# Gelu as a fused table function, or from Square and Tanh with two VectorE passes

## What was changed

gelu(x) = 0.5 x (1 + tanh(c (x + a x^3))). Before, ScalarE computed it in one pass (Gelu_apprx_tanh). After, ScalarE squares x into hx; VectorE forms (hx + 1/a) * x; ScalarE takes Tanh with the scale c a; VectorE forms (hx + 1) * x; and the factor 0.5 goes into the product with up. The orders of ScalarE's and VectorE's programs within a pair are changed; TensorE's and GpSimd's code is as before, and still waits for h_gelu and h_prod.

```diff
--- before.py
+++ after.py
@@ -44,6 +44,7 @@
 B11, B21, B22, T1, T2, T3, T4 = range(OPS)
 C11, C22, C21, C12 = range(4)
 LN_EPS, RMS_EPS = 1e-5, 1e-6
+GELU_C, GELU_A = 0.7978845608028654, 0.044715
 RSQRT_SEED = 1597463007.0
 GATE, UP, DOWN = range(UNITS)
 LN2_ROWS = (0, 8, 14, 16)
@@ -222,6 +223,9 @@
         x1t_ps, x1t_hi, x1t_lo = sem("x1t_ps"), sem("x1t_hi"), sem("x1t_lo")
         g_ps, g_copy, g_sum = sem("g_ps"), sem("g_copy"), sem("g_sum")
         u_ps, u_copy, u_sum = sem("u_ps"), sem("u_copy"), sem("u_sum")
+        h_sq = [sem(f"h_sq{n}") for n in range(4)]
+        h_arg = [sem(f"h_arg{n}") for n in range(4)]
+        h_tanh = [sem(f"h_tanh{n}") for n in range(4)]
         h_gelu = [sem(f"h_gelu{n}") for n in range(4)]
         h_prod = [sem(f"h_prod{n}") for n in range(4)]
         h_hi = [sem(f"h_hi{n}") for n in range(4)]
@@ -492,8 +496,12 @@
             def copy(dst, src, signal):
                 A(dst, src[:], ACT.Copy).then_inc(signal, 1)
 
-            def gelu_of(n, src):
-                A(hx[n][:], src[:], ACT.Gelu_apprx_tanh).then_inc(h_gelu[n], 1)
+            def square_of(n, src, pair):
+                A(hx[n][:], src[:], ACT.Square).then_inc(h_sq[n], 1)
+
+            def tanh_of(n, pair):
+                act.wait_ge(h_arg[n], pair + 1)
+                A(hx[n][:], hx[n][:], ACT.Tanh, scale=GELU_C * GELU_A).then_inc(h_tanh[n], 1)
 
             def high_of(n, pair):
                 act.wait_ge(h_prod[n], pair + 1)
@@ -523,49 +531,53 @@
                     high_of(C21, P_ - 1)
                 if p == 1 and not ready:
                     down_hi(3 * q + DOWN, 1)
-                act.wait_ge(g_sum, 3 * P_ + 1)
-                gelu_of(C11, GB)
                 act.wait_ge(g_ps, 7 * P_ + 3)
                 wait(act, u_sum, 3 * P_)
                 copy(cxb[:], GA, g_copy)
+                act.wait_ge(g_sum, 3 * P_ + 1)
+                square_of(C11, GB, P_)
                 if first:
                     ot_hi_(TILES - 1)
+                act.wait_ge(g_ps, 7 * P_ + 5)
+                wait(act, h_lo[C22], P_)
+                copy(hx[C22][:], GA, g_copy)
                 if p == 0 and not ready:
                     act.wait_ge(u_ps, 14 * q)
                     for piece in range(2):
                         wide_hi(3 * q + UP, 2 * q + UP, wuh, piece)
                 if not first:
                     high_of(C12, P_ - 1)
-                act.wait_ge(g_ps, 7 * P_ + 5)
-                wait(act, h_lo[C22], P_)
-                copy(hx[C22][:], GA, g_copy)
                 act.wait_ge(g_sum, 3 * P_ + 2)
-                gelu_of(C22, cxa)
+                square_of(C22, cxa, P_)
                 act.wait_ge(g_ps, 7 * P_ + 6)
                 wait(act, h_lo[C21], P_)
-                gelu_of(C21, GA)
+                square_of(C21, GA, P_)
                 x1(16, 17)
+                tanh_of(C21, P_)
+                tanh_of(C22, P_)
                 if p == 1 and not last:
                     act.wait_ge(g_ps, 7 * P_ + 7)
                     wide_hi(3 * q + 3 + GATE, 2 * q + 2 + GATE, wgh, 0)
+                tanh_of(C11, P_)
+                if p == 1 and not last:
+                    wide_hi(3 * q + 3 + GATE, 2 * q + 2 + GATE, wgh, 1)
                 act.wait_ge(g_sum, 3 * P_ + 3)
                 wait(act, h_lo[C12], P_)
-                gelu_of(C12, GC)
-                if p == 1 and not last:
-                    wide_hi(3 * q + 3 + GATE, 2 * q + 2 + GATE, wgh, 1)
+                square_of(C12, GC, P_)
                 x1(18, 19)
                 act.wait_ge(u_ps, 7 * P_ + 1)
                 act.wait_ge(h_gelu[C22], P_ + 1)
                 copy(cxa[:], UA, u_copy)
                 x1(20, 21)
+                act.wait_ge(u_ps, 7 * P_ + 3)
+                copy(cxb[:], UA, u_copy)
                 wait(act, y_ps, 8 * P_ - 4)
                 high_of(C11, P_)
-                act.wait_ge(u_ps, 7 * P_ + 3)
-                copy(cxb[:], UA, u_copy)
                 x1(22, 23, 24, 25)
                 act.wait_ge(u_ps, 7 * P_ + 5)
                 act.wait_ge(u_sum, 3 * P_ + 1)
                 copy(cxa[:], UA, u_copy)
+                tanh_of(C12, P_)
                 x1(26, 27, 28, 29, 30, 31)
 
             blocks(act, pair)
@@ -898,9 +910,21 @@
             def total(dst, a, b, signal):
                 V.tensor_tensor(dst, a[:], b, ALU.add).then_inc(signal, 1)
 
+            def arg(n, src, pair):
+                dve.wait_ge(h_sq[n], pair + 1)
+                V.scalar_tensor_tensor(out=hx[n][:], in0=hx[n][:], scalar=1.0 / GELU_A,
+                                       in1=src[:], op0=ALU.add, op1=ALU.mult
+                                       ).then_inc(h_arg[n], 1)
+
+            def gelu(n, src, pair):
+                dve.wait_ge(h_tanh[n], pair + 1)
+                V.scalar_tensor_tensor(out=hx[n][:], in0=hx[n][:], scalar=1.0, in1=src[:],
+                                       op0=ALU.add, op1=ALU.mult).then_inc(h_gelu[n], 1)
+
             def prod(n, src, pair):
                 dve.wait_ge(h_gelu[n], pair + 1)
-                V.tensor_tensor(hx[n][:], hx[n][:], src[:], ALU.mult).then_inc(h_prod[n], 1)
+                V.scalar_tensor_tensor(out=hx[n][:], in0=hx[n][:], scalar=0.5, in1=src[:],
+                                       op0=ALU.mult, op1=ALU.mult).then_inc(h_prod[n], 1)
 
             def low_of(n, pair):
                 dve.wait_ge(h_hi[n], pair + 1)
@@ -941,56 +965,68 @@
                 if not done:
                     up_22(P_ - 1)
                     up_21(P_ - 1)
+                if not first:
+                    low_of(C22, P_ - 1)
                 dve.wait_ge(g_ps, 7 * P_ + 2)
                 dve.wait_ge(g_copy, 3 * P_ + 1)
                 total(GB[:], GB, hx[C11][:], g_sum)
                 if not first:
-                    low_of(C22, P_ - 1)
                     up_12(P_ - 1)
-                    low_of(C21, P_ - 1)
                     dve.wait_ge(u_sum, 3 * P_)
                     prod(C12, UC, P_ - 1)
-                    low_of(C12, P_ - 1)
+                    low_of(C21, P_ - 1)
                 if first:
                     ot_lo_(TILES - 1)
+                if p == 0 and not ready:
+                    unit_bits(3 * q + DOWN)
                 if p == 1 and ready:
                     unit_bits(UNITS + GATE)
+                dve.wait_ge(g_copy, 3 * P_ + 3)
+                total(cxa[:], GC, hx[C22][:], g_sum)
                 if p == 1 and not last:
                     unit_scale(3 * q + 3 + GATE)
-                dve.wait_ge(g_copy, 3 * P_ + 3)
-                total(cxa[:], GC, hx[C22][:], g_sum)
+                y(0)
+                if not first:
+                    low_of(C12, P_ - 1)
+                arg(C22, cxa, P_)
+                y(1)
+                arg(C21, GA, P_)
+                y(2)
                 if first:
                     add_x1(TILES - 1)
                     stats2(2)
-                y(0)
-                y(1)
+                x1(16, 17)
+                arg(C11, GB, P_)
+                gelu(C22, cxa, P_)
                 dve.wait_ge(g_ps, 7 * P_ + 7)
                 total(GC[:], GC, cxb[:], g_sum)
-                x1(16, 17, 18, 19)
-                y(2)
                 y(3)
-                if p == 0 and not ready:
-                    unit_bits(3 * q + DOWN)
+                gelu(C21, GA, P_)
                 y(4)
+                x1(18, 19)
+                arg(C12, GC, P_)
                 if p == 0 and not ready:
                     unit_scale(3 * q + DOWN)
+                x1(20, 21)
                 dve.wait_ge(u_ps, 7 * P_ + 2)
                 dve.wait_ge(u_copy, 3 * P_ + 1)
                 total(UB[:], UB, cxa[:], u_sum)
-                x1(20, 21)
+                gelu(C11, GB, P_)
+                if p == 1 and not last:
+                    unit_bits(3 * q + 3 + UP)
+                y(5)
                 dve.wait_ge(u_sum, 3 * P_ + 1)
                 prod(C11, UB, P_)
-                y(5)
-                low_of(C11, P_)
-                if p == 1 and not last:
-                    unit_bits(3 * q + 3 + UP)
-                y(6)
                 if p == 0 and not ready and not last:
                     unit_bits(3 * q + 3 + GATE)
                 if p == 1 and not last:
                     unit_scale(3 * q + 3 + UP)
+                y(6)
+                low_of(C11, P_)
                 y(7)
-                x1(22, 23, 24, 25, 26, 27)
+                x1(22, 23, 24, 25)
+                gelu(C12, GC, P_)
+                x1(26, 27)
                 if first:
                     up_22(0)
                     up_21(0)
```

## What the kernel has to compute

```python
gate = jnp.einsum('th,nh->tn', xt, Wg)
up = jnp.einsum('th,nh->tn', xt, Wu)
gelu = jnp.tanh(0.7978845608028654 * (gate + 0.044715 * gate ** 3)) * gate * 0.5 + gate * 0.5
inter = gelu * up
out = jnp.einsum('tn,hn->th', inter, Wd)
...
x = x + _L0_ffn_ref(_layernorm(x, axis=-1), ...)
```

## Baseline

| | |
|---|---|
| device time, median of 3 runs | 1329.19 us (1327.29 to 1329.35) |
| the profiled execution: time, span | 1329.35 us, 1327.3 us |
| TensorE (PE) busy | 1289.1 us, 97% |
| VectorE (DVE) busy | 963.1 us, 73% |
| ScalarE (ACT) busy | 475.6 us, 36% |
| GpSimd (POOL) busy | 438.3 us, 33% |
| chain that ended last, by engine | PE 89%, DVE 8%, issue 2%, ACT 1% |

### One profiled run, no edit

The page is one execution under the profiler, slowest core; times in us unless marked ns, Lnnn a source line. Parts: engine busy times, 40 slices in busy tenths (PEclk is TensorE's granted clock), DMA queues, the critical chain, the costliest instruction groups (busy, mean ns, idle before and its releaser), DMA issues.

```text
span 1327.3 us, 19595 instructions
## 1 busy us (share of the span) xinstructions
PE 1289.1 (97%) x6796; PEld 1059.7 (80%) x6796; DVE 963.1 (73%) x1650; ACT 475.6 (36%) x798; POOL 438.3 (33%) x360
## 2 busy tenths in 40 slices
PE   8899999998899999999999999999999999999998
PEld 5678777887678888888888888888888888888887
DVE  7798988889666676667676677667676676767665
ACT  5333333333443333333333333333333333333331
POOL 2333554465433223232413223232413222232410
PEclk9899999998999999999999999999999999999999
DMA  9000000000010110100010110100010100100003
GB/s 318 8 2 9 18 9 1 1 2 0 1 33 17 32 32 24 31 24 24 24 32 16 32 32 24 32 24 24 24 32 16 32 31 18 38 24 24 24 9 119
DMA packets 21774, 40.17 MB, mean 30 GB/s; under 512 B 2660, under 2 KB 2916, under 8 KB 21604
## 3 DMA queue, kind: packets, MB, share of 16 engines
q1 hardware_dynamic: 21060, 39.47, 9.3%
q10 hardware_dynamic: 672, 0.13, 0.0%
HBM read 35.40 MB, written 4.19 MB: 30 GB/s over the span
## 4 chain that ended last, share of the span: by engine, by line
PE 89%; DVE 8%; issue 2%; ACT 1%; POOL 0%; DVEq 0%; ACTq 0%
PE bank L1303 15%; PE bank L1306 15%; PE bank L1305 15%; PE bank L1161 12%; PE bank L1163 12%; PE bank L1162 12%; PE bank L1175 2%; PE bank L1251 1%; PE bank L1268 1%; PE bank L1408 1%; DVE nt_t L596 1%; PE bank L1258 1%; PE bank L1291 1%; DVE xol L800 1%; DVE nt_v L592 0%
## 5 line engine op out<-in xcount | busy, mean ns | idle before, releaser
L891 DVE TENSOR_TENSOR acc<-acc,bank 128x512 f32<-128x512 f32 x248 | 169.4, 683 | 129.2 <-PE bank L1163 129.2
L1161 PE MATMUL bank<-wdh,hh 128*128 128x512 f32 x512 | 199.3, 389 | 0.0
L1163 PE MATMUL bank<-wdh,hl 128*128 128x512 f32 x512 | 199.2, 389 | 0.0
L1162 PE MATMUL bank<-wdl,hh 128*128 128x512 f32 x512 | 199.2, 389 | 0.0
L1303 PE MATMUL bank<-xoh,wgh 128*128 128x512 f32 x448 | 176.6, 394 | 3.7 <-DVE xol L800 2.4
L1303 PE MATMUL bank<-xoh,wuh 128*128 128x512 f32 x448 | 175.4, 392 | 0.7 <-ACT cxa L493 0.7
L1305 PE MATMUL bank<-xol,wgh 128*128 128x512 f32 x448 | 175.1, 391 | 0.0
L1306 PE MATMUL bank<-xoh,wgl 128*128 128x512 f32 x448 | 175.0, 391 | 0.0
L1306 PE MATMUL bank<-xoh,wul 128*128 128x512 f32 x448 | 174.8, 390 | 0.0
L1305 PE MATMUL bank<-xol,wuh 128*128 128x512 f32 x448 | 174.5, 390 | 0.0
L907 DVE TENSOR_TENSOR hl<-hx,hh 128x512 fp32r<-128x512 f32 x128 | 114.3, 893 | 52.1 <-ACT hh L500 51.7
(11 more groups left out here) (157 smaller groups left out, 2364.1 us busy)
## 6 DMA issues: line engine op xcount, KB each, us to landing
stg<-packed_dram SPq DMA_DIRECT2D x48, 256.0 KB, 2.6
stg<-scales_dram SPq DMA_DIRECT2D x48, 256.0 KB
out_dram<-acc SPq DMA_DIRECT2D x16, 256.0 KB, 2.0
acc<-x_dram SPq DMA_DIRECT2D x3, 1024.0 KB, 14.5
w_in<-wq_dram SPq DMA_DIRECT2D x2, 512.0 KB, 5.2
w_in<-wk_dram SPq DMA_DIRECT2D x2, 512.0 KB, 7.1
w_in<-wv_dram SPq DMA_DIRECT2D x2, 512.0 KB, 9.0
w_in<-wo_dram SPq DMA_DIRECT2D x2, 512.0 KB, 11.2
```

The costliest lines, as they stand in the source:

```text
L891: V.tensor_tensor(row, row, BY[j % 2][:], ALU.add).then_inc(y_add, 1)
L1161: pe.matmul(dst, w_h, x_h, start=start, stop=False)
L1162: pe.matmul(dst, w_h, x_l, start=False, stop=False)
L1163: return pe.matmul(dst, w_l, x_h, start=False, stop=stop)
```

## Measured

The edit cost 1.1% of the run time.

The changed kernel takes 1343.0 us (1342.42 to 1344.53) against 1329.27 us (1327.29 to 1330.15) for the kernel before in the same runs: ratio of the means 1.0107, 95% interval 1.009 to 1.0125, so 1.1% slower. The forecast was 1331.0 us with a range of 1328.0 to 1339.0.

A forecast was written before the change was run, and what follows sets the result against it. The prediction took TensorE, busy all the time in the feed-forward pairs, as the bound: 1329.2 us plus 0.7 (last pair), 0.7 (first pair) and 0.4 (allowance, steady pairs) gave 1331.0 us, range 1328.0 to 1339.0.

The forecast's parts named there:

- the term for the steady pairs: Steady pairs: down-row adds have 0 to 0.7 us spare, a VectorE pass beside GpSimd can take 1.36 us; 0.4 us allowed.
- The other side that the prediction named: Down-row add's margin missed in every pair, 0.3 us in each of 31, about 9 us: 1340 us; slower overall 0.37.
- The place named for those pairs: Pairs not splitting up weights: the sixth down row's add is among the tightest places, 0 to 0.7 us to spare.
- Pass prices: VectorE in each pair: a scalar_tensor_tensor takes 685 ns, so only the eight new passes count, 5.5 us.
- VectorE's load: Feed-forward pairs: VectorE, before at 20.2 and 21.1 us, comes to about 26 of 30 us with the new passes.
- The conclusion that the sum of the load does not bind: Feed-forward pairs: VectorE's about 26 of 30 us stays under TensorE, so by sums nothing changes.
- The last pair: C12's Tanh and Gelu product come between ScalarE's copy and VectorE's sum; TensorE starts its last up product 0.7 us later.
- The first pair: TensorE already waits for VectorE's xol; new passes between these groups add about 0.7 us net.

## Afterwards

### Why the prediction was wrong

The prediction took 1329.2 us and added 0.7 us in the last pair, 0.7 in the first and 0.4 in all steady pairs.

**The main cause.** The 13.7 us lost are nearly all one collision, once for each block of weights. The new VectorE pass (hx + 1/a) * cxa of tile C22 reads both operands from SBUF while GpSimd subtracts the up weights' low parts, also from SBUF. In all 15 pairs with p = 0 after the first it takes 2.60 or 2.61 us instead of 0.68, the add of the second down row stands behind it in VectorE's order, and TensorE waits for that add: 15 waits, each with a block that is 0.83 us longer than before, 12.4 us. With only the add moved ahead of that pass, and the same passes on all engines, the kernel took 1330.11 us (ratio to the kernel before 0.9998, interval 0.9985 to 1.0011). With only GpSimd's instructions there cut to a seventh, it took 1331.21 us (1.0013, 1.0001 to 1.0026).

**The step that failed** is the term for the steady pairs. The prediction named the right place (the second down row's add in the pairs that split the up weights) and the right cause (a VectorE pass is stretched while GpSimd runs), but priced a pass there at 1.36 us, from a single row, and put 0.4 us on all steady pairs together; they cost 12.4 us. That row was of a pass which met GpSimd's first instruction and was done near the start of the second; the new pass behind it meets the second and is held until that ends. The stretch is not a factor on the pass but what is left of the other engine's instruction: the new pass was issued at 788.05, GpSimd ended at 790.11, the pass at 790.65. The trace of the kernel before already held a longer case, 15 times, of an operation that takes 0.69 us alone; the pass, a subtraction with both operands in SBUF, starts just behind GpSimd's second instruction (864.50) and ends 0.55 us behind that instruction's end (865.80):

```profile
863.25 2.54 POOL L1065 TENSOR_TENSOR wdl<-ws,wdh 128x512 fp32r<-128x512 f32 x2 [20.39 <-ACT wdh L400]
864.58 1.77 DVE L907 TENSOR_TENSOR hl<-hx,hh 128x512 fp32r<-128x512 f32 x1
```

The sum that was missing is short. GpSimd's two instructions take 4.66 us, the held pass ends 0.54 us behind them and the add takes about 0.6 us more, 5.8 us from GpSimd's start, and in the changed order of ScalarE GpSimd starts only 5.1 us before TensorE is due at the down row that needs the bank (7.8 us in the kernel before). That is 0.7 us too late, however short the held pass is. By the same sum (an estimate) this pass would be in time with GpSimd's start as in the kernel before; but with only ScalarE's high parts put back ahead of its copy, the hold moved to two passes of VectorE's weight unpacking in front of the sum of C22, TensorE waited 0.9 us for that sum in 13 blocks, and the kernel took 1346.1 us (ratio 1.0136): the two orders and the new pass have to be judged together.

The Trainium skill has this rule, on its page "SBUF — State Buffer", in the section "SBUF: two separate sides": the port pair that VectorE and GpSimd share is an "exclusive lock" and not a split of bandwidth; a VectorE instruction with two SBUF inputs contends for it with a GpSimd instruction that reads SBUF, and the loser blocks for the whole instruction. The runs agree: 2.60 us with cxa in SBUF, 0.68 with a PSUM operand in the same place, GpSimd at work in both.

**The other side that the prediction named** was this wait, at 0.3 us in each of 31 pairs, 9 us, 1340 us. Its size of the sum was near, its make-up not: 0.83 us in 15 pairs. In the 16 others nothing was lost, although the pass was stretched in 15 of them too (1.22 us). The place named for those pairs, the add of the sixth down row, was in time; with the new pass reading a PSUM bank instead of cxa (the kernel took 1336.78 us) it was the one that TensorE waited for, 0.2 us, 14 times.

**Pass prices** were right: the new passes with a PSUM operand measured 677 and 682 ns against the 685 forecast. **VectorE's load** was right on average (25.0 and 27.4 us in pairs of 30.4 and 30.6 us; "about 26 of 30"), though partly by luck: about 1.2 us a pair of it is time in which the new pass was held (2.60 us in one pair of a block and 1.22 in the other, for 0.68). The conclusion that the sum of the load does not bind was right too: with the add moved ahead VectorE is busy 1124.2 us and the time is that of the kernel before.

**The last pair** was right in its chain and near in its size. ScalarE's Tanh of C12 and the gelu step come between its copy and the sum, and TensorE starts the last up product late:

```profile
1321.32 0.60 ACT L497 ACTIVATE cxa<-bank 128x512 f32<-128x512 f32 x1 [4.32 <-PE bank L1342]
1321.81 0.62 ACT L504 ACTIVATE hx<-hx 128x512 f32<-128x512 f32 x1
...
1322.46 0.69 DVE L921 SCALAR_TENSOR_TENSOR hx<-hx,bank 128x512 f32<-128x512 f32 x1 [1.82 <-ACT hx L504]
1323.07 0.68 DVE L911 TENSOR_TENSOR cxa<-bank,cxa 128x512 f32<-128x512 f32 x1
...
1323.81 0.50 PE L1339 MATMUL bank<-xoh,wuh 128*128 128x512 f32 x1 [0.19 <-DVE cxa L911]
```

TensorE starts the last up product 1.85 us behind the product before it, for 1.49 in the kernel before, so 0.36 us later and not 0.7; the end, from the last A22 product on, takes 17.64 us against 17.07, 0.6 for the 0.7 forecast. Where the rest of that arises was not looked into. It stays when the add is moved ahead, and is not seen in that kernel's time.

**The first pair** lost more than forecast, 1.6 us for 0.7. TensorE's transposes wait for VectorE's xol, and the new passes stand between those:

```profile
360.93 1.01 PE L1327 MATMUL bank<-idt,ws 128*128 128x128 f32 x6 [1.21 <-DVE xol L812]
...
365.18 1.06 PE L1327 MATMUL bank<-idt,stg 128*128 128x128 f32 x8 [1.85 <-DVE xol L812]
...
372.00 1.06 PE L1327 MATMUL bank<-idt,ws 128*128 128x128 f32 x8 [2.29 <-DVE xol L812]
```

The first of these waits shrank (1.21 us for 1.79), since the sum of C12 now stands behind the xol of that group, but one of 1.85 us is new, and one of 2.29 us stands where before there was one of 0.98 us, for GpSimd. Stretches before this one differ by 1 us and more between runs (-1.0 us in the changed kernel, +1.8 with the add ahead, at the same matmul), so that a net of this size is hardly seen in the whole.

### What to carry to other kernels

Before counting a VectorE pass, new or moved, at its free-standing price, ask whether its operands lie in SBUF and whether a GpSimd instruction runs at that time (both did in every held operation found here but one, a tensor_scalar); if so, price it by when that instruction ends, and after each move look at what now stands beside GpSimd. In a fixed order, put a pass that may be held behind the one that the bottleneck engine waits for: that one move took the whole loss back here, with every pass still in place. Load of 85% on a helper engine is no loss in itself; look for the one deadline behind the longest single pass.

### What the runs showed of the hardware

- A VectorE pass of 128x512 f32 with two SBUF operands (0.69 us alone) took up to 2.60 us beside a GpSimd tensor_tensor of 128x896 that was running, and ended 0.55 us after it, in each of the 15 cases; so did the held passes of 1.36, 1.77, 2.01, 2.39 and 2.49 us with two SBUF operands in the other traces (0.546 to 0.553 us). With one PSUM operand it took 0.68 us in that place. An int32 tensor_tensor of the same shape, both operands in SBUF, took 2.50 us beside the same GpSimd work, and an int32 tensor_scalar with one operand (0.42 us alone) took 2.38 or 2.39 us in 12 of 15 cases and 2.35 in one, ending 0.28 to 0.29 us behind GpSimd's first instruction. It seems to go both ways: the GpSimd instruction that began while the held subtraction finished took 2.58 us, its twin 2.13.
- A shown wait of TensorE costs more than its figure: 0.62 us of idle put the next matmul 0.78 us late and the one behind it came after 0.34 us instead of 0.23; a block took 60.76 us, and 59.84 in the two runs without a steady wait. Waits of 0.17 or 0.18 us went with blocks of 60.32 us, waits of 0.91 us with blocks of 61.06. So each cost about 0.3 us more than it shows.
- A ScalarE Square or Tanh of 128x512 took about 0.6 us, like the Gelu pass, and the Gelu table's load (1.28 us, in the first pair) is gone, with no gain to be seen, as it was off the path.
